# One DMA transpose for two units of layer 2's attention, and a negated masked sum in layer 4's

## The chip, the core and the metric

The kernel runs on 1 core of a Trainium2 chip, in one launch. The time is the device time of that core in microseconds (us): the median of three executions, and beside them one execution under the profiler, from which every row below is taken.

## The reference, cut to what matters

The program is a chain of eight layers over x, 4 x 256 tokens of 256 numbers: x = x + tanh(g) * f(layernorm(x)). Layers 0, 1, 3, 5 and 7 are feed-forward or expert layers, 6 is a product in a simulated 8-bit format. The change touches the two attention layers, 2 and 4.

Layer 2 is a cross attention of 16 heads of 16 columns. All 1024 tokens form one sequence, and the probabilities are rounded to 255 steps:

```python
q = _fq_sym(q, axis=-1); k = _fq_sym(k, axis=-1); v = _fq_sym(v, axis=2)
attn = jnp.einsum('bhqd,bhkd->bhqk', q, k)
attn = jax.nn.softmax(attn.astype(jnp.float32), axis=-1)
attn = _fq_unsigned(attn, axis=-1)
out = jnp.einsum('bhqk,bhkd->bhqd', attn, v)
```

Layer 4 is a self attention of 32 heads of 8 columns within each of the 4 batches (256 x 256 scores), with a mask that is added to the scores, and a second attention to an adapter whose result is added:

```python
scores = jnp.einsum('bhqd,bhkd->bhqk', q, k) * inv_sqrt_d
scores = scores + attention_mask
scores = jnp.maximum(scores, jnp.finfo(scores.dtype).min)
w = jax.nn.softmax(scores.astype(jnp.float32), axis=-1).astype(q.dtype)
attn_output = jnp.einsum('bhqk,bhkd->bhqd', w, v)
a_scores = jnp.tanh(gate) * jax.nn.softmax(a_scores.astype(jnp.float32), axis=-1).astype(q.dtype)
attn_output = attn_output + jnp.einsum('bhqk,bhkd->bhqd', a_scores, a_v)
```

## The kernel before, in words

Each engine has its own program, written out by hand in the order in which it is to run, and semaphores join them. G[2, ...] and G[4, ...] are the counters of the two attention layers.

**Layer 2.** The work is cut into 128 units, n = 0 to 127: 4 groups g of 4 heads, and in each group 32 units v, one head and one tile of 128 queries each. A unit goes through five stations:

- TensorE, scores(n) (line 1502): two products of 512 columns into one of three pairs of PSUM banks (S2_BUFS = 3).
- VectorE, maximum(g, s, v) (line 2594): one pass over the 1024 scores, whose accumulated minimum is the bias of the exponential. Its full-size output is not used by anybody; it goes to ffbuf.
- ScalarE (line 1900): the exponential, rounded to 16-bit integers, into one of five buffers p2 (P2_BUFS = 5), with the row's sum.
- SyncE, turn_probabilities2 (lines 632 to 639): one DMA transpose for each unit, 128 x 1024 numbers of 2 bytes, into one of six buffers p2_t (P2T_BUFS = 6), two of them in each of xt_hi and xt_lo.
- TensorE, values(n) (lines 1507 to 1517): eight products with the turned probabilities, into bank 6 or 7.

TensorE's loop at unit n (lines 1531 to 1540) waits for exponential n, issues scores(n + 3), then values(n - 4) (P2_LAG = 4), and at v = 8 and 16 turns the next group's queries and keys (turn_group, line 1492) into the bank that the group before has left. ScalarE copies the turned ones out at v = 10 and 18 (line 1886). VectorE normalises the group before at v = P2_LAG + 3 = 7 (lines 2603 and 2606). GpSimd stages the next group's operands (stage, line 901) after the last values of the group before. ScalarE may write p2[n % 5] only when the transpose of unit n - 5 has landed (semaphores land5), and SyncE may issue into p2_t[n % 6] only when values(n - 6) are done. Behind the transposes SyncE's queue holds the loads of expert weights for layer 3.

**Layer 4.** Again 128 units: 8 groups of 4 heads, 16 units u each (a tile of queries and a pair of heads). TensorE's scores (line 1567) go to banks 0 to 3. On VectorE, maxima(n) (lines 2667 and 2673) takes the adapter's maximum, then for each head one pass that adds the mask, writes the sum to masked and accumulates its maximum into small[:, 0]. ScalarE's exp_bias (line 1950) makes from the two maxima of a unit the two biases, minus the maximum plus ln 1024 (ln_ps); then two exponentials (line 1962) write p4. The probabilities are split in a high and a low half of 16 bits: the high half is cast on GpSimd (line 994), for each fourth unit on ScalarE (line 1972), the low half is always subtracted on GpSimd (line 996). SyncE turns two units with one DMA transpose of 2048 columns (line 676), beside transposes of staged heads (line 651) and of queries (line 660). The adapter's own exponentials follow on ScalarE seven units later (lines 1943 and 1944), their low half on VectorE (line 2704). ScalarE may write p4 for unit n only when the low half of unit n - 3 is done.

The two lines of the bias, and the buffers of layer 2:

```python
nc.scalar.activation(small[:, 1, c:c + 2], small[:, 0, c:c + 2], ACT.Identity, scale=-1.0,
                     bias=ln_ps[:, :]).then_inc(G[4, "nb"], 1)
...
p2_f = [ag[:, n * T:(n + 1) * T] for n in (12, 13, 14, 8, 11)]
p2_t = [xt_hi[:, 0, :], xt_hi[:, 1, :], xt_lo[:, 0, :], xt_lo[:, 1, :],
        ag[:, 2 * T:3 * T], ag[:, 5 * T:6 * T]]
```

ag is a part of the tensor arena, which is the name that the profile shows for p2, for the staged and turned operands and for p4.

## Time and profile before

| what | value |
| --- | --- |
| three executions | 1346.86, 1346.95 and 1350.3 us, median 1346.95 |
| profiled execution: its own time | 1353.6 us |
| profiled execution: span | 1351.5 us |
| busy in the span: TensorE, VectorE, ScalarE, GpSimd | 79%, 79%, 56%, 55% |
| layer 2's attention, first score pass to last landing | 364 to 553 us |
| layer 4's attention, first mask pass to last product | 773 to 1063 us |

The span runs from the first to the last instruction of the profiled execution; its own time has 2.1 us more around it. PE is TensorE, PEld its weight loads, DVE VectorE, ACT ScalarE, POOL GpSimd, and SPq the queue of DMA instructions that SyncE issues; SyncE has no column of busy time. A row of busy time by stretch has the stretch, its length, then busy us (and the number of instructions) of PE, PEld, DVE, ACT and POOL, the granted share of TensorE's clock, the mean busy share of the 16 DMA engines and the GB/s that they moved. A row of a timeline gives start and length in us, and in brackets how long the engine stood idle before it and whose result ended that.

### The profile page before, as it was taken

The page shows a single profiled execution, that of the slowest core. Times are in us where ns is not written, and L with a number is a line of the kernel's source. Part 1 is how long each engine was busy: PE and PEld are TensorE (multiplying, and loading weights), DVE is VectorE, ACT ScalarE, POOL GpSimd, SP SyncE. Part 2 cuts the span into 40 slices and gives each one's busy share as a digit, 9 for nine tenths or more (in the row PEclk, how much of TensorE's full clock was granted, in tenths as well). Part 3 has the DMA queues.
Part 4 walks back from the last instruction along what each step waited for, and adds up shares of the span by engine and source line. Part 5 has one row for each costly group of instructions (what it writes and reads, how often), then busy time and mean ns, then how long its engine had stood idle before and what let it go on. Part 6 is the DMA issues. An engine that isn't in the chain of part 4 may idle for free.

```text
span 1351.5 us, 30740 instructions
## 1 busy us (share of the span) xinstructions
PE 1069.7 (79%) x11431; PEld 709.7 (53%) x11431; DVE 1071.8 (79%) x2451; ACT 757.5 (56%) x1506; POOL 744.4 (55%) x831
## 2 busy tenths in 40 slices
PE   5840599990699998559998638888889899997998
PEld 3530498970333332437886415556556655653565
DVE  7989476657898899587886799999999576669784
ACT  4437333330498898324442449999999443335432
POOL 4797677756101230013343369999999747771461
PEclk8965799996755555758999955555555699997999
DMA  9952365543098999426873249899998311110000
GB/s 357 404 223 82 94 127 124 130 137 94 23 178 187 187 184 184 100 67 171 221 201 102 55 93 163 156 155 169 158 159 150 81 44 58 48 48 24 24 25 32
DMA packets 399875, 176.32 MB, mean 130 GB/s; under 512 B 362864, under 2 KB 381552, under 8 KB 397296
## 3 DMA queue, kind: packets, MB, share of 16 engines
q1 hardware_dynamic: 393632, 158.79, 50.9%
q0 software_dynamic: 4800, 13.11, 3.3%
q10 hardware_dynamic: 1296, 2.48, 0.6%
q8 instruction: 90, 1.47, 0.5%
q14 instruction: 57, 0.47, 0.2%
HBM read 63.04 MB, written 22.81 MB: 64 GB/s over the span
## 4 chain that ended last, share of the span: by engine, by line
PE 37%; DVE 22%; POOL 15%; issue 9%; ACT 8%; DMA 7%; SPq 1%; ACTq 0%; POOLq 0%; DVEq 0%
PE s_all L1091 23%; PE bank L1091 4%; ACT arena L1900 3%; DMA xt_lo<-arena 3%; POOL ffbuf L863 2%; POOL c_lo L996 2%; POOL c_hi L996 2%; POOL arena L996 2%; PE s_all L1502 2%; PE s_all L1309 1%; PE s_all L1098 1%; DVE stats L2061 1%; PE bank L1309 1%; ACT arena L1753 1%; DVE arena L2251 1%
## 5 line engine op out<-in xcount | busy, mean ns | idle before, releaser
L1091 PE MATMUL s_all<-xt_hi,arena 128*96 128x128 f16 (+2 forms) x1448 | 202.3, 277 | 11.0 <-DVE xt_lo L2082 5.3
L2594 DVE CUSTOM_DVE_ANT_0 ffbuf<-s_all,small 128x1024 f32<-128x1024 f32 x128 | 162.8, 1283 | 14.5 <-PE s_all L1502 14.4
L1900 ACT ACTIVATE arena<-s_all,small 128x1024 int16<-128x1024 f32 x128 | 153.8, 1203 | 14.7 <-DMA xt_lo<-arena 8.5
L1502 PE MATMUL s_all<-arena 32*128 32x512 f16 x256 | 130.1, 610 | 12.4 <-ACT arena L1900 11.2
L1091 PEld LDWEIGHTS s_all<-xt_hi,arena 128*128 128x128 f16 (+1 forms) x1448 | 105.1, 106 | 61.6 <-DVE xt_lo L2082 6.0
L888 POOL DMA_INDIRECT arena<-rows,slot_misc x24 | 28.0, 1168 | 177.8 <-DVE slot_misc L2228 174.1
L783 POOL TENSOR_TENSOR arena<-arena,ws_col 128x768 f16<-128x768 f32 (+1 forms) x36 | 50.4, 1399 | 137.2 <-PE bank L1091 130.2
L1098 PE MATMUL s_all<-zeros 128*128 128x512 f16 x124 | 38.6, 474 | 109.6 <-DVE moments L2067 59.0
L1962 ACT ACTIVATE arena<-ffbuf,small 128x256 f32<-128x256 f32 x256 | 115.4, 504 | 0.3
L1567 PE MATMUL s_all<-arena 32*128 32x256 f16 x512 | 85.4, 399 | 36.6 <-DVE small L2673 33.3
L1091 PE MATMUL s_all<-arena 128*96 128x96 f16 (+4 forms) x1260 | 104.3, 249 | 5.4 <-DVE arena L2432 3.2
L1091 PEld LDWEIGHTS s_all<-arena 128*96 128x96 f16 (+4 forms) x1260 | 85.3, 116 | 26.8 <-issue 9.2
L1091 PE MATMUL bank<-arena 128*128 128x9 f16 (+1 forms) x1200 | 85.4, 209 | 17.1 <-DMA arena<-c_hi 8.3
L2432 DVE TENSOR_TENSOR arena<-ffbuf,arena 128x512 f16<-128x512 f32 x72 | 75.2, 1045 | 29.8 <-ACT arena L1792 29.6
L1091 PEld LDWEIGHTS bank<-arena 128*128 128x128 f16 x1200 | 67.9, 103 | 58.5 <-issue 20.2
L2673 DVE CUSTOM_DVE_ANT_0 ffbuf<-s_all,ffbuf 128x256 f32<-128x256 f32 x256 | 97.0, 415 | 0.0
L2667 DVE TENSOR_REDUCE small<-s_all 128x2 f32<-128x512 f32 x128 | 87.1, 681 | 7.7 <-PE s_all L1567 7.5
L1785 ACT ACTIVATE ffbuf<-s_all 128x512 f32<-128x512 f32 x72 | 42.6, 592 | 88.8 <-PE s_all L1091 88.8
L1792 ACT ACTIVATE arena<-ffbuf 128x512 f16<-128x512 f32 x72 | 45.3, 629 | 83.7 <-DVE ffbuf L2426 83.7
L1091 PE MATMUL s_all<-xt_lo,arena 128*128 128x512 f16 (+2 forms) x472 | 90.2, 307 | 0.6 <-DMA xt_lo<-slots 0.6
L2426 DVE SCALAR_TENSOR_TENSOR ffbuf<-s_all,ffbuf 128x512 f32<-128x512 f32 x72 | 49.5, 688 | 51.8 <-ACT ffbuf L1785 51.6
L1618 PE MATMUL s_all<-arena 32*128 32x256 f16 x256 | 77.2, 403 | 8.7 <-DMA arena<-arena 3.6
(415 smaller groups left out, 2853.7 us busy)
## 6 DMA issues: line engine op xcount, KB each, us to landing
arena<-in_w_pairs SPq DMA_DIRECT2D x16, 1024.0 KB, 9.8
arena<-in_w_experts SPq DMA_DIRECT2D x48, 320.0 KB, 4.4
arena<-in_w_blocks SPq DMA_DIRECT2D x36, 384.0 KB, 3.0
slots<-zeros SPq DMA_DIRECT2D x1, 8064.0 KB, 32.2
outs<-xn SPq DMA_DIRECT2D x63, 128.0 KB, 2.0
arena<-arena SPq DMA_TRANSPOSE x133, 3.1
arena<-in_w_attn SPq DMA_DIRECT2D x4, 512.0 KB, 10.1
x<-in_x_in SPq DMA_DIRECT2D x2, 512.0 KB, 4.6
```

The costliest lines, as they stand in the source:

```text
L996: nc.gpsimd.tensor_tensor(hl[:, HALF:2 * HALF], p, hl[:, 0:HALF], ALU.subtract).then_inc(a4_lo, 1)
L1091: m = nc.tensor.matmul(outp, lhs, rhs, start=(first and n == 0), stop=(last and n == len(steps) - 1), skip_group_check=True)
L1098: nc.tensor.matmul(bank[3][:, :], zeros16[:, 0:P], zeros16[:, :], start=True, stop=True, skip_group_check=True)
L1502: m = nc.tensor.matmul(bank[2 * (n % S2_BUFS) + h][:, :], turned[s][0][r:r + 32, i * P:(i + 1) * P], turned[s][1][r:r + 32, h * HALF:(h + ...
L1567: return nc.tensor.matmul(bank[2 * (n % 2) + h][:, a_ * S:(a_ + 1) * S], q_t[r:r + 32, i * P:(i + 1) * P], (k_t, ak_t)[a_][r:r + 32, b * S ...
L1618: return nc.tensor.matmul(bank[4 + k % 2][:, kt * S:(kt + 1) * S], turned[s][2][r:r + 32, j * P:(j + 1) * P], q2_t[m % 2][r:r + 32, :], st ...
L1900: nc.scalar.activation(p2[n % P2_BUFS], s2[n % S2_BUFS], ACT.Exp, bias=small[:, 1, s * L2_UNITS + v:s * L2_UNITS + v + 1], scale=scale_g[s ...
L1962: m = nc.scalar.activation(p4[n % P4_BUFS][:, h, :], masked[:, n % 2, h, :], ACT.Exp, bias=small[:, 1, c:c + 1], scale=1.0)
L2432: nc.vector.tensor_tensor(hid_lo[:, h, :], hid[:, h, :], hid_hi[:, h, :], ALU.subtract).then_inc(s_hl, 1)
L2594: nc.vector.tensor_tensor_reduce(out=ffbuf[:, n % 2 * T:(n % 2 + 1) * T], in0=s2[(g * L2_UNITS + v) % S2_BUFS], in1=log_step[:, i, g * HPG ...
L2667: nc.vector.tensor_reduce(small[:, 0, c + 32:c + 34], s2_all[:, 2 * (n % 2):2 * (n % 2) + 2, S:2 * S], AX.X, ALU.max)
L2673: m = nc.vector.tensor_tensor_reduce(out=masked[:, n % 2, h, :], in0=bank[2 * (n % 2) + h][:, 0:S], in1=mask_sb[:, b, q, :], scale=1.0, sc ...
```

## The change

In layer 2, p2_pair has three buffers of two units each and p2t_pair four; SyncE waits for two exponentials and issues one transpose of 2048 columns, with semaphore land5 for each pair. TensorE's values stand six units behind instead of four, the turning of the next group moves from v = 8 and 16 to 12 and 18, ScalarE's copies from 10 and 18 to 14 and 20, and VectorE's normalising from 7 to 9 (through P2_LAG + 3). The staged and turned operands of this layer get a layout of their own (staging2, turned2), VectorE's unused output goes to unused2, and two of the four targets lie in ffbuf. In layer 4, VectorE's pass multiplies the masked sum by -1 and accumulates a minimum straight into small[:, 1]; ScalarE's exponential takes scale -1.0 and that minimum as its bias; exp_bias and the constant ln 1024 are gone, so the probabilities are no longer multiplied by 1024 (their row's sum is not either).

```diff
@@ -111,7 +111,6 @@
 VS = 16.0
-PS = 1024.0
 MAGIC = 1.5 * 2.0 ** 23
@@ -126,9 +125,9 @@
 S2_BUFS = 3
-P2_BUFS = 5
-P2T_BUFS = 6
-P2_LAG = 4
+P2_PAIRS = 3
+P2T_PAIRS = 4
+P2_LAG = 6
 P2_SCALE = 2.0 ** 24
@@ -289,12 +288,15 @@
         turned = [[ag[:, (6 + 3 * s + n) * T:(7 + 3 * s + n) * T] for n in range(3)] for s in range(2)]
+        staging2 = [[ag[:, (2 * s + n) * T:(2 * s + n + 1) * T].rearrange("p (t h c) -> p t h c", t=NT, h=HPG)
+                     for s in range(2)] for n in range(2)]
+        turned2 = [[ag[:, (4 + 2 * s + n) * T:(5 + 2 * s + n) * T] for n in range(2)] for s in range(2)]
         v2_st = ag[:, 15 * T:16 * T].rearrange("p (s t c) -> p s t c", s=2, t=NT)
 
-        p2 = [ag[:, n * T:(n + 1) * T].bitcast(I16) for n in (12, 13, 14, 8, 11)]
-        p2_f = [ag[:, n * T:(n + 1) * T] for n in (12, 13, 14, 8, 11)]
-        p2_t = [xt_hi[:, 0, :], xt_hi[:, 1, :], xt_lo[:, 0, :], xt_lo[:, 1, :],
-                ag[:, 2 * T:3 * T], ag[:, 5 * T:6 * T]]
+        p2_pair = [ag[:, n * T:(n + 2) * T] for n in (8, 10, 12)]
+        p2t_pair = [xt_hi[:, :, :].rearrange("p a t -> p (a t)"), xt_lo[:, :, :].rearrange("p a t -> p (a t)"),
+                    ffbuf[:, T:2 * T].bitcast(F16), ffbuf[:, 2 * T:3 * T].bitcast(F16)]
+        unused2 = [ffbuf[:, 0:T], region[:, 2 * R + R // 2:3 * R]]
 
@@ -309,7 +311,6 @@
         pa_hl = [y[:, k, 0:T] for y in (aw_hi, aw_lo) for k in range(KT)]
-        ln_ps = sb("ln_ps", [P, 1])
         VC = L4_DIM + 1
@@ -506,7 +507,7 @@
         a4_apv = sem("a4_apv")
-        land5 = [sem(f"land5{j}") for j in range(P2_BUFS)]
+        land5 = [sem(f"land5{j}") for j in range(XT1_BUFS)]
 
@@ -631,12 +632,12 @@
 
-                for n in range(L2_ALL):
-                    sp.wait_ge(G[2, "exp"], n + 1)
-                    if n >= P2T_BUFS:
-                        sp.wait_ge(G[2, "pv"], n + 1 - P2T_BUFS)
-                    sp.dma_start(p2_t[n % P2T_BUFS].rearrange("p (k q) -> p k q", k=NT), p2_f[n % P2_BUFS],
-                                 transpose=True).then_inc(land5[n % P2_BUFS], 16)
+                for j in range(L2_ALL // 2):
+                    sp.wait_ge(G[2, "exp"], 2 * j + 2)
+                    if j >= P2T_PAIRS:
+                        sp.wait_ge(G[2, "pv"], 2 * (j - P2T_PAIRS) + 2)
+                    sp.dma_start(p2t_pair[j % P2T_PAIRS].rearrange("p (k q) -> p k q", k=2 * NT), p2_pair[j % P2_PAIRS],
+                                 transpose=True).then_inc(land5[j % P2_PAIRS], 16)
 
@@ -902,7 +903,7 @@
                     kv = kn[:, :, c].rearrange("p t (h d) -> p t h d", h=HPG)
-                    q_st, k_st = staging[0][s], staging[1][s]
+                    q_st, k_st = staging2[0][s], staging2[1][s]
                     if not peeled:
@@ -1490,7 +1491,7 @@
                         m = nc.tensor.transpose(bank16[b][:, i * P:(i + 1) * P],
-                                                staging[n][s][:, i, :, :].rearrange("p h c -> p (h c)"), ident16[:, :])
+                                                staging2[n][s][:, i, :, :].rearrange("p h c -> p (h c)"), ident16[:, :])
                     m.then_inc(G[2, "tp"], 1)
@@ -1499,19 +1500,20 @@
                     for h in range(2):
-                        m = nc.tensor.matmul(bank[2 * (n % S2_BUFS) + h][:, :], turned[s][0][r:r + 32, i * P:(i + 1) * P],
-                                             turned[s][1][r:r + 32, h * HALF:(h + 1) * HALF], start=True, stop=True)
+                        m = nc.tensor.matmul(bank[2 * (n % S2_BUFS) + h][:, :], turned2[s][0][r:r + 32, i * P:(i + 1) * P],
+                                             turned2[s][1][r:r + 32, h * HALF:(h + 1) * HALF], start=True, stop=True)
                     m.then_inc(G[2, "s"], 1)
                     s, h, i = g % 2, v // NT, v % NT
-                    pe.wait_ge(land5[n % P2_BUFS], landed1(n % P2_BUFS) + n // P2_BUFS * 16 + 16)
+                    j, first = n // 2, n % 2 * T
+                    pe.wait_ge(land5[j % P2_PAIRS], landed1(j % P2_PAIRS) + j // P2_PAIRS * 16 + 16)
                     if v == 0 and g < 2:
                         m = nc.tensor.matmul(bank[6 + g % 2][:, i * 64 + h * 16:i * 64 + (h + 1) * 16],
-                                             p2_t[n % P2T_BUFS][:, k * P:(k + 1) * P],
+                                             p2t_pair[j % P2T_PAIRS][:, first + k * P:first + (k + 1) * P],
                                              v2_st[:, s, k, h * 16:(h + 1) * 16],
@@ -1534,8 +1536,8 @@
                         values(n - P2_LAG)
-                    if g + 1 < L2_GROUPS and v in (8, 16):
-                        turn_group(g + 1, 1 - g % 2, v // 8 - 1)
+                    if g + 1 < L2_GROUPS and v in (12, 18):
+                        turn_group(g + 1, 1 - g % 2, v // 18)
                 for n in range(L2_ALL - P2_LAG, L2_ALL):
@@ -1883,27 +1885,28 @@
                     act.wait_ge(G[2, "tp"], g * 2 + (n + 1))
-                    nc.scalar.activation(turned[s][n], bank16[6 + g % 2], ACT.Copy).then_inc(G[2, "te"], 1)
+                    nc.scalar.activation(turned2[s][n], bank16[6 + g % 2], ACT.Copy).then_inc(G[2, "te"], 1)
 
                 act.wait_ge(G[2, "tp"], 1)
-                nc.scalar.activation(turned[0][1], bank16[6], ACT.Copy).then_inc(G[2, "te"], 1)
+                nc.scalar.activation(turned2[0][1], bank16[6], ACT.Copy).then_inc(G[2, "te"], 1)
                 context4(6, 7)
                 act.wait_ge(G[2, "tp"], 2)
-                nc.scalar.activation(turned[0][0], bank16[7], ACT.Copy).then_inc(G[2, "te"], 1)
+                nc.scalar.activation(turned2[0][0], bank16[7], ACT.Copy).then_inc(G[2, "te"], 1)
                 for n in range(L2_ALL):
                     act.wait_ge(G[2, "nb"], n + 1)
-                    if n >= P2_BUFS:
-                        act.wait_ge(land5[n % P2_BUFS], landed1(n % P2_BUFS) + n // P2_BUFS * 16)
-
-                    nc.scalar.activation(p2[n % P2_BUFS], s2[n % S2_BUFS], ACT.Exp,
+                    j, first = n // 2, n % 2 * T
+                    if j >= P2_PAIRS:
+                        act.wait_ge(land5[j % P2_PAIRS], landed1(j % P2_PAIRS) + j // P2_PAIRS * 16)
+
+                    nc.scalar.activation(p2_pair[j % P2_PAIRS][:, first:first + T].bitcast(I16), s2[n % S2_BUFS], ACT.Exp,
                                          bias=small[:, 1, s * L2_UNITS + v:s * L2_UNITS + v + 1],
                                          ).then_inc(G[2, "exp"], 1)
-                    if g + 1 < L2_GROUPS and v in (10, 18):
-                        copy_group(g + 1, 1 - s, v // 8 - 1)
+                    if g + 1 < L2_GROUPS and v in (14, 20):
+                        copy_group(g + 1, 1 - s, v // 20)
                 output_projection(2)
@@ -1944,26 +1947,17 @@
 
-                def exp_bias(n):
-                    c = n // L4_UNITS % 2 * 64 + 2 * (n % L4_UNITS)
-                    act.wait_ge(G[4, "chain"], n + 1)
-                    nc.scalar.activation(small[:, 1, c:c + 2], small[:, 0, c:c + 2], ACT.Identity, scale=-1.0,
-                                         bias=ln_ps[:, :]).then_inc(G[4, "nb"], 1)
-
-                exp_bias(0)
                 for n in range(L4_ALL + ADAPTER_LAG):
                         g, u = n // L4_UNITS, n % L4_UNITS
-                        act.wait_ge(G[4, "nb"], n + 1)
+                        act.wait_ge(G[4, "chain"], n + 1)
                         if n >= P4_BUFS:
                             m = nc.scalar.activation(p4[n % P4_BUFS][:, h, :], masked[:, n % 2, h, :], ACT.Exp,
-                                                     bias=small[:, 1, c:c + 1], scale=1.0)
+                                                     bias=small[:, 1, c:c + 1], scale=-1.0)
                         m.then_inc(G[4, "exp"], 1)
-                        if n + 1 < L4_ALL:
-                            exp_bias(n + 1)
                     if n < L4_ALL and act_casts(n):
@@ -2568,7 +2562,7 @@
                         for o_ in (0, L2_DIM):
-                            m = nc.vector.tensor_scalar(staging[0][0][:, :, :, o_:o_ + L2_DIM], v, -MAGIC, None, ALU.add)
+                            m = nc.vector.tensor_scalar(staging2[0][0][:, :, :, o_:o_ + L2_DIM], v, -MAGIC, None, ALU.add)
                         m.then_inc(a2_q0, 1)
@@ -2591,7 +2585,7 @@
                         dve.wait_ge(G[2, "nb"], n - 1)
-                    nc.vector.tensor_tensor_reduce(out=ffbuf[:, n % 2 * T:(n % 2 + 1) * T], in0=s2[(g * L2_UNITS + v) % S2_BUFS],
+                    nc.vector.tensor_tensor_reduce(out=unused2[n % 2], in0=s2[(g * L2_UNITS + v) % S2_BUFS],
                                                    in1=log_step[:, i, g * HPG + h:g * HPG + h + 1].broadcast_to([P, T]),
@@ -2672,9 +2666,9 @@
                                                            in0=bank[2 * (n % 2) + h][:, 0:S],
-                                                           in1=mask_sb[:, b, q, :], scale=1.0, scalar=F32_MIN,
-                                                           op0=ALU.add, op1=ALU.max,
-                                                           accum_out=small[:, 0, c + h:c + h + 1])
+                                                           in1=mask_sb[:, b, q, :], scale=-1.0, scalar=-F32_MIN,
+                                                           op0=ALU.add, op1=ALU.min,
+                                                           accum_out=small[:, 1, c + h:c + h + 1])
                     m.then_inc(G[4, "chain"], 1)
@@ -2808,7 +2802,6 @@
             nc.vector.memset(eps[:, :], EPS)
-            nc.vector.memset(ln_ps[:, :], float(np.log(PS)))
             nc.vector.memset(weights[:, :, :], 0.0)
             dve.wait_ge(s_setup, 1)
```

## Rows read from the trace of the kernel before

**Rows 1.** Busy time by stretch: in layer 2, in layer 4, in layer 2's start.
```profile
364.00:548.00 184.00, 166.68 (x1294) 55.95 (x1291) 165.93 (x264) 167.22 (x263) 27.93 (x33) 0.51 0.93 180
805.00:911.00 106.00, 91.09 (x1473) 62.21 (x1470) 99.81 (x318) 103.85 (x262) 101.78 (x163) 0.50 0.89 157
366.00:386.00 20.00, 18.16 (x118) 5.47 (x118) 19.05 (x31) 19.89 (x32) 1.07 (x2) 0.50 0.82 171
```

**Rows 2.** Timeline of SyncE's queue in layer 2: start, length, instruction, how many.
```profile
366.98 2.59 SPq L638 DMA_TRANSPOSE xt_hi<-arena  x2
...
375.40 2.60 SPq L638 DMA_TRANSPOSE xt_hi<-arena  x2
378.10 2.61 SPq L638 DMA_TRANSPOSE xt_lo<-arena  x2
...
546.93 4.15 SPq L638 DMA_TRANSPOSE xt_hi<-arena  x2
```

**Rows 3.** VectorE's score pass: its line in all, and its timeline at two places.
```profile
L2594 DVE CUSTOM_DVE_ANT_0 ffbuf<-s_all,small x128: 1274/1284/1286, 364.3 to 543.3; 128x1024 f32<-128x1024 f32 x128
...
384.10 1.28 DVE L2594 CUSTOM_DVE_ANT_0 ffbuf<-s_all,small 128x1024 f32<-128x1024 f32 x1
...
389.20 1.28 DVE L2594 CUSTOM_DVE_ANT_0 ffbuf<-s_all,small 128x1024 f32<-128x1024 f32 x1
...
391.34 1.28 DVE L2594 CUSTOM_DVE_ANT_0 ffbuf<-s_all,small 128x1024 f32<-128x1024 f32 x1 [0.85 <-PE s_all L1502]
...
417.94 1.29 DVE L2594 CUSTOM_DVE_ANT_0 ffbuf<-s_all,small 128x1024 f32<-128x1024 f32 x1
...
420.14 1.27 DVE L2594 CUSTOM_DVE_ANT_0 ffbuf<-s_all,small 128x1024 f32<-128x1024 f32 x1
```

**Rows 4.** Waits in layer 2, 364 to 550: us in total, times, longest.
```profile
DVE ffbuf L2594 <- PE s_all L1502: 14.4, 15, 2.3
...
ACT arena L1900 <- DMA xt_lo<-arena: 8.5, 8, 3.0
```

**Rows 5.** The chain that ended last, at the end of layer 2.
```profile
544.65 1.29 ACT arena L1900 x2
...
549.83 2.84 DMA xt_hi<-arena
552.72 0.40 PE bank L1513 x8
```

**Rows 6.** Layer 4: ScalarE's bias line, and GpSimd's waits from 805 to 1050.
```profile
L1950 ACT ACTIVATE small<-small,ln_ps x128: 279/293/325, 773.8 to 1046.9; 128x2 f32<-128x2 f32 x128
...
POOL c_hi L994 <- DMA arena<-c_hi: 2.9, 2, 1.9
POOL c_lo L994 <- ACT arena L1962: 0.8, 2, 0.5
POOL c_hi L994 <- ACT arena L1962: 0.3, 1, 0.3
```

**Rows 7.** Transposes by line (issue ns min/median/max): 1024, 256 and 2048 columns; landing.
```profile
L638 SPq DMA_TRANSPOSE xt_lo<-arena x42: 1247/1259/2923, 369.6 to 542.9; - x42
...
DMA to landing us min/median/max: 2.7/2.8/5.8
...
L660 SPq DMA_TRANSPOSE arena<-arena x32: 1167/1196/2357, 785.8 to 1049.7; - x32
...
L676 SPq DMA_TRANSPOSE arena<-arena x11: 1317/1686/3797, 796.3 to 1047.0; - x11
...
DMA to landing us min/median/max: 3.7/4.5/7.0
```

**Rows 8.** Layer 4's pairs one by one (issued at 796.25, 825.62, 1005.92): us to landing.
```profile
arena<-arena SPq DMA_TRANSPOSE x1, 3.8
...
xt_hi<-arena SPq DMA_TRANSPOSE x1, 5.5
...
arena<-c_hi SPq DMA_TRANSPOSE x1, 6.1
```

## The prediction

> **What bounds the kernel now.** I read the busy time by stretch first. Layer 2's attention, 364 to 548 us, has VectorE, ScalarE and TensorE at 90% and more and the 16 DMA engines at 0.93; layer 4's, 805 to 911 us of it shown, has VectorE at 94%, ScalarE at 98% and GpSimd at 96% [rows 1]. Shares don't say which of them is waited for, so I went on to the queues.
>
> In layer 2 it is SyncE, which is in no busy column. Its queue issues 128 transposes of 1024 columns, shown two to a row: a row takes 2.61 us and the next starts 2.70 us after it, so one transpose costs SyncE 1.35 us, and from the first issue to the end of the last there is no pause, 366.98 to 551.08 us or 184.1 us [rows 2]. Of this 64 x 2.70 = 172.8 us is the ordinary rate; the other 11.3 us lies in the longer rows, 11 of which take 2.9 us or more, as the last does with 4.15. VectorE's pass over one unit's scores starts every 1.275 us where nothing holds it (384.10 to 389.20 us, four steps), so SyncE is 0.075 us a unit slower and falls behind for good [rows 3]. The arrears show in the waits: ScalarE stands 8.5 us for a landing before it may overwrite a buffer, and VectorE 14.4 us for TensorE's scores, which come after ScalarE's exponential [rows 4]. At the end the last exponential is done at 545.94 us, and the last transpose lands only at 549.83 + 2.84 = 552.67 us [rows 5].
>
> In layer 4 ScalarE's bias instruction is 128 x 0.293 = 37.5 us [rows 6]. But between 805 and 1050 us GpSimd hardly waits: 2.9 us for landings and 0.8 + 0.3 + 0.3 = 1.4 us for ScalarE [rows 6], where of two such waits of 0.3 one row stands. GpSimd, with the low halves of the probabilities, sets the pace there.
>
> **The change, layer 2.** Sums are against the profiled execution (1353.6 us, span 1351.5); the median of the runs, 1346.95, is 6.65 lower, and I take the gain off both alike.
>
> Issue: 128 transposes become 64 of 2048 columns. Pairs of that size are issued in layer 4 (line 676): 1.32 us at least, 1.69 in the median, against 1.26 for 1024 columns and 1.20 for 256 [rows 7]. Per pair of units SyncE then needs 1.3 to 1.7 us, up to 3.8 when hit, of 2.55: it is no longer late. The same bytes move.
>
> Pace: what is late next is VectorE's pass with TensorE's scores behind it. Its first pass starts at 364.3 and its last at 543.3, 179.0 us for 127 steps [rows 3]. At 1.275 us that is 161.9. To it come six steps in which TensorE turns the next group's queries or keys first (391.34 - 389.20 - 1.275 = 0.87 each, 5.2) and three with the normalising of a group (420.14 - 417.94 - 1.275 = 0.93 each, 2.8). The change moves these to other units (12 and 18 for 8 and 16, copies at 14 and 20, normalising at 9 for 7) and removes none; GpSimd's staging, which waits for the previous group's last product, has as many steps before the first turn or more. Sum 169.9, gain 9.1 us. TensorE is granted 0.5 of its clock here, the 1.2 GHz level [rows 1]; I take it to stay there, and a rise could only shorten this.
>
> The new wait: ScalarE's exponential of unit 2j+6 waits until pair j has landed (three pair buffers for five single ones). Pair j is issued when unit 2j+1 is done, and four steps lie between, 4 x 1.275 = 5.1 us; before, a single buffer came round after four steps too, for a landing of 2.8. Behind ScalarE's wait stand its further exponentials, then TensorE's scores three units on, then VectorE. Layer 4's pairs land 3.7 us after issue at least, 4.5 in the median [rows 7]; those read from the arena, as the new ones are, took 3.7 to 3.9 us in 11 of the 14 that I looked at one by one, and 5.2 to 5.6 in the other three, when something else held them up [rows 8]. I take 3.8, as near to this source as any row is: no wait in the ordinary pair, and 0.1 to 0.5 us in a hit one. At 11 hits of 0.2 us the loss is 2.2 us; the ends are 0 and, at 0.8 a hit, 9. The Trainium skill (DMA: Bandwidth & Descriptors, section Anatomy of one DMA) fits a GpSimd-issued DMA as 2.0 us fixed plus the bytes at 436 GB/s; as an estimate a pair's extra 256 KB would cost 0.6 us, it would land at 3.4, and the hits would cost nearer 1 us than 2.2. The rows have 3.7 - 2.7 = 1.0 us or more for the extra half, and the sum goes by them.
>
> TensorE's products wait one pair further back (lag 6 for 4): after unit 2j+6 there are over 6 us since the issue, so they wait for less than ScalarE does. SyncE's own wait for a free target of four pairs has eight units' room.
>
> Tail: from the last exponential's end to the last landing is now 552.67 - 545.94 = 6.7 us, since SyncE is behind. Afterwards it is 0.1 + 3.8, and a product group of 0.40 us more follows the last landing, since two units hang on it: 4.3 us, gain 2.4. The expert weight loads behind the transposes on SyncE start earlier by as much and wait for nothing new. VectorE's unused output moves to another buffer in the same memory: nothing.
>
> Layer 2: 9.1 - 2.2 + 2.4 = **9.3 us**.
>
> **The change, layer 4.** 128 bias instructions of 0.293 us go from ScalarE. Hidden behind GpSimd, nearly all of them; if that cover were gone, VectorE with 94% would be next. What can come back is GpSimd's wait for ScalarE, 1.4 us [rows 6], one instruction on the way to GpSimd's first full stretch and one after the last maximum, 0.3 each: **2.0 us**, with 0 and, if the landing waits go too, 4.9 as ends. VectorE's pass takes a minimum for a maximum: the same operation with a minimum, layer 2's, runs 1.28 us for 1024 columns [rows 3], and layer 4's pass is not made longer by any row; I put 0. The memset of the constant is off every path.
>
> Sum: 9.3 + 2.0 = 11.3. 1353.6 - 11.3 = 1342.3 for the profiled execution; 1346.95 - 11.3 = **1335.7 us** for the median.
>
> **Rivals.** *The three pair buffers become the bound (slower).* Place: ScalarE's wait before an exponential. Six units then take the landing plus two exponentials, and each landing time above 5.1 us costs that excess 21 times. For: pairs from another source landed in 6.1 us twice [rows 8], and 7.0 occurs [rows 7]. At 6.1 us: 21 x 1.0 = 21 lost against 9.1, the tail is 6.6 instead of 6.7, layer 4 gives 2: some 10 slower, 1357. It decides from a landing of about 5.6 us on. Against: arena sources at 3.8, and in layer 2 no other transposes come between. 5%.
>
> *The DMA engines are the bound.* They are at 0.93 for 184 us, and pairs may cost them more: layer 4's stretch has 0.89 for 157 GB/s, layer 2's 0.93 for 180, so 10% more busy time per byte [rows 1], 171 x 1.1 = 188 us against 184.1. Less the tail's and layer 4's gains the time would be 1347: no change. Against: where no row is long the share is only 0.82 (366 to 386 us) at SyncE's rate, so VectorE's rate needs 0.82 x 1.35 / 1.275 = 0.87. The Trainium skill (Trainium Kernel Development and Optimization, Key Constraints) says that all queues' DMAs run on the same 16 engines, so that spreading the issue saves issue time alone; by it this rival would hold wherever issue time isn't scarce. Here the trace has issue time scarce, 184.1 of 184.1 us. 7%.
>
> *The pair's issue costs as much as two singles,* so SyncE stays the bound and only layer 4's 2 us come: 1345, no change. Against: 1.20, 1.26, 1.32 us for 256, 1024, 2048 columns [rows 7]; for: medians up to 1.69 and more under load. 4%.
>
> *ScalarE is layer 4's bound after all:* 98% busy. Then the stage shrinks to VectorE's 94%, some 10 us more of the 245: 1326. Against: GpSimd's 4.3 us of waits. 4%.
>
> **How the numbers follow.** The forecast has 80%, the rivals 5, 7, 4 and 4%. A difference under 0.3%, 4 us, can't be told from none here. Within the forecast, the worst cost of the hits with nothing from layer 4 leaves 2.5 us, the best is 11.5 + 4.9 = 16.4. So faster takes 76 of its 80 and the last rival, 0.80; the same the 4 left, the second and the third rival, 0.15; slower 0.05. The range runs from 1329, the best case with 1.5 us to spare for the pace, to 1345, the third rival; outside lie the slower rival, the strongest of the last one and parts of the others.
>
> **What would show it.** Right: 64 transposes on line 638's successor, with pauses between them; VectorE's steps at 1.275 us in most of the stage and its passes over in about 172 us; ScalarE's waits for landings under 4 us; last landing about 4 us after the last exponential; in layer 4 no bias instruction, GpSimd's stretch unbroken and as long as before within 2 us, ScalarE idle instead. Wrong: landings over 5.1 us in ordinary pairs, issues of 2.5 us, VectorE slower than 1.275 without a late landing, or a layer 4 that is shorter by far more than 2 us.

## The result and the profile after

The changed kernel takes 1340.85 us (median; 1333.79 to 1342.38) where the kernel before, run beside it, takes 1349.07 (1346.86 to 1353.89): ratio 0.9932, 95% interval 0.9911 to 0.9953, some 9 us less. A second series gave 0.9909 (0.9888 to 0.9931), some 12 us less. The forecast of 1335.7 is 5.2 us below the first median, and 2.1 of that is its starting point: the kernel before has a median of 1346.95 in the three runs shown ahead of the prediction and of 1349.07 here. The profiled execution took 1341.56 us, with a span of 1339.8 (1351.5 before).

The first place to look is SyncE's queue in layer 2, as [rows 2]: start, length, instruction, how many.

```profile
367.30 1.59 SPq L639 DMA_TRANSPOSE xt_hi<-arena  x1
369.84 1.32 SPq L639 DMA_TRANSPOSE xt_lo<-arena  x1
372.25 4.79 SPq L639 DMA_TRANSPOSE ffbuf<-arena  x2
377.33 1.64 SPq L639 DMA_TRANSPOSE xt_hi<-arena  x1
...
535.16 5.85 SPq L639 DMA_TRANSPOSE ffbuf<-arena  x2
541.06 2.00 SPq L692 DMA_DIRECT2D arena<-in_w_experts  x4
```

Where one row before started 0.1 us after the end of the one ahead of it, the queue now stands still: 367.30 + 1.59 = 368.89, and the next pair starts at 369.84. SyncE is no longer late; it waits for the exponentials. The line as a whole, with the durations in ns (min/median/max), who waited for it, and the landing:

```profile
L639 SPq DMA_TRANSPOSE ffbuf<-arena x32: 1594/1660/3802, 372.3 to 537.7; - x32
L639 SPq DMA_TRANSPOSE xt_hi<-arena x16: 1578/1588/3610, 367.3 to 530.1; - x16
L639 SPq DMA_TRANSPOSE xt_lo<-arena x16: 1317/1317/2136, 369.8 to 532.6; - x16
...
  ACT arena L1903: 3.5, 5
...
DMA to landing us min/median/max: 3.6/3.8/6.2
```

A pair costs SyncE 1.3 to 1.7 us at the median of the 2.55 that two units take, up to 3.8 at worst, and lands in 3.8 at the median, both as the prediction took them. ScalarE waits 3.5 us for landings in all. VectorE's score pass, as [rows 3], first to last in either of its two targets:

```profile
L2588 DVE CUSTOM_DVE_ANT_0 ffbuf<-s_all,small x64: 1276/1284/1285, 363.4 to 533.8; 128x1024 f32<-128x1024 f32 x64
L2588 DVE CUSTOM_DVE_ANT_0 arena<-s_all,small x64: 1279/1284/1285, 364.7 to 535.1; 128x1024 f32<-128x1024 f32 x64
```

The passes take 535.1 - 363.4 = 171.6 us (the timeline has 363.45 and 535.06) for 179.0. The waits in layer 2, as [rows 4]:

```profile
DVE ffbuf L2588 <- PE s_all L1503: 5.1, 6, 0.8
...
DVE arena L2588 <- PE s_all L1503: 2.4, 5, 0.9
ACT arena L1903 <- DMA ffbuf<-arena: 2.0, 2, 1.1
...
ACT arena L1903 <- DMA xt_hi<-arena: 1.0, 2, 0.6
ACT arena L1903 <- DMA xt_lo<-arena: 0.4, 1, 0.4
```

VectorE's wait for scores has halved, 5.1 + 2.4 = 7.5 us for 14.4. The chain at the end of layer 2, as [rows 5]:

```profile
536.22 1.47 ACT arena L1903 x3
537.69 0.02 issue
537.71 5.38 DMA ffbuf<-arena
543.09 0.05 issue
543.13 0.61 PE bank L1515 x16
```

The last landing comes 543.09 - 537.69 = 5.4 us after the last exponential (6.7 before): a gain of 1.3. Two units now hang on it, so the products behind it take 0.61 us for 0.40; with them, as the forecast counted, the gain is 1.1 us, where 2.4 was forecast (1.4 in a second profile of the same kernel). The busy time, as [rows 1], in layer 2 and in layer 4's stretch, moved by 7 us:

```profile
363.00:547.00 184.00, 168.18 (x1332) 58.47 (x1333) 166.83 (x267) 167.65 (x264) 27.91 (x33) 0.50 0.98 191
798.00:904.00 106.00, 87.36 (x1471) 61.27 (x1470) 99.52 (x322) 97.91 (x211) 101.78 (x163) 0.50 0.89 157
```

In layer 4 ScalarE's 103.85 us of work fell to 97.91; GpSimd's 101.78 and VectorE's share stayed. GpSimd's waits there, 798 to 1040 us, as [rows 6], are down to two:

```profile
POOL c_lo L995 <- ACT arena L1958: 0.5, 1, 0.5
POOL arena L995 <- ACT arena L1958: 0.4, 1, 0.4
```

By stage, in the profiled executions of all kernels that were run (us; score passes: first start to last start; tail: end of the last exponential to the start of the last product; layer 3: from there to the first masked pass; layer 4: that to the end of the last low half):

| kernel | score passes | tail | layer 3 | layer 4 |
|---|---|---|---|---|
| before | 179.0 | 7.0 | 220.1 | 277.7 |
| changed, first / second | 171.6 / 170.8 | 5.9 / 5.6 | 222.6 / 217.9 | 272.7 / 274.0 |
| layer 2's part alone | 171.8 | 5.8 | 222.7 | 278.1 |
| layer 4's part alone | 177.3 | 6.9 | 221.9 | 274.0 |
| pairs as two singles | 179.8 | 7.2 | 222.5 | 276.9 |
| before, 64 casts | 179.2 | 7.0 | 220.3 | 282.5 |
| changed, four pair buffers | 169.2 | 6.0 | 224.2 | 273.9 |
| changed, last pair split | 171.0 | 5.1 | 220.4 | 273.7 |
| changed, 64 casts | 171.2 | 5.6 | 222.3 | 271.2 |
| changed, 48 casts | 171.5 | 5.7 | 221.5 | 269.8 |
| the three edits together | 169.2 | 4.8 | 223.1 | 271.2 |
| changed, half the products | 167.8 | 5.1 | 222.5 | 272.6 |

Two profiles alone would have told that layer 3 gives back 2.5 us. The same changed kernel profiled twice has 222.6 and 217.9 there, so layer 3 says nothing about the change.

### The profile page after: what moved, and what is told of

The parts are those of the page before. It is cut to its first block, busy times and chain, and to the rows that moved or that the text cites. A ratio compares the mean times of both kernels' runs of the same rounds, so it can differ in the third digit from the quotient of the medians.

```text
span 1339.8 us, 30484 instructions
## 1 busy us (share of the span) xinstructions
PE 1065.4 (80%) x11431; PEld 706.8 (53%) x11431; DVE 1070.4 (80%) x2450; ACT 739.2 (55%) x1378; POOL 740.1 (55%) x831
## 4 chain that ended last, share of the span: by engine, by line
PE 36%; DVE 23%; POOL 17%; issue 11%; ACT 7%; DMA 5%; SPq 0%; ACTq 0%; POOLq 0%; DVEq 0%
PE s_all L1092 24%; PE bank L1092 4%; ACT arena L1903 3%; POOL c_lo L997 3%; POOL arena L997 3%; POOL c_hi L997 3%; POOL ffbuf L864 2%; PE s_all L1310 2%; DMA ffbuf<-arena 1%; PE bank L1310 1%; DVE xt_lo L2076 1%; DVE ffbuf L2420 1%; POOL c_lo L995 1%; DVE stats L2055 1%; ACT arena L1755 1%
## 5 line engine op out<-in xcount | busy, mean ns | idle before, releaser
L1569 PE MATMUL s_all<-arena 32*128 32x256 f16 x512 | 83.4, 400 | 31.1 <-DVE small L2667 27.7
L2588 DVE CUSTOM_DVE_ANT_0 ffbuf<-s_all,small 128x1024 f32<-128x1024 f32 x64 | 82.1, 1284 | 5.1 <-PE s_all L1503 5.1
L2588 DVE CUSTOM_DVE_ANT_0 arena<-s_all,small 128x1024 f32<-128x1024 f32 x64 | 82.2, 1284 | 2.5 <-PE s_all L1503 2.4
```

The lines of the kernel that those rows point to most:

```text
L1569: return nc.tensor.matmul(bank[2 * (n % 2) + h][:, a_ * S:(a_ + 1) * S], q_t[r:r + 32, i * P:(i + 1) * P], (k_t, ak_t)[a_][r:r + 32, b * S ...
L2588: nc.vector.tensor_tensor_reduce(out=unused2[n % 2], in0=s2[(g * L2_UNITS + v) % S2_BUFS], in1=log_step[:, i, g * HPG + h:g * HPG + h + 1] ...
```

## The experiments

**Either part alone.** In the changed kernel layer 4's lines go back to what they were; in the kernel before only layer 4's lines change:

```diff
-in1=mask_sb[:, b, q, :], scale=-1.0, scalar=-F32_MIN, op0=ALU.add, op1=ALU.min, accum_out=small[:, 1, ...]
+in1=mask_sb[:, b, q, :], scale=1.0, scalar=F32_MIN, op0=ALU.add, op1=ALU.max, accum_out=small[:, 0, ...]
...
+                        if n + 1 < L4_ALL:
+                            exp_bias(n + 1)
```

> The change without its layer 4 part: the pairs of layer 2 stay, the biases and the maximum of before return. Theory (the two parts add, and each stage has its own bound: SyncE's issue in layer 2, GpSimd with its waits in layer 4): layer 2 from the first score pass to the last landing takes 179.6 us as in the changed kernel (188.3 before), layer 4 from the first masked pass to the last low half 277.7 us as before; in all 8 to 9 us under the kernel before, ratio 0.9935. Rival 1 (layer 4's 5 us come from somewhere else, such as when the transfers of the stage fall after an earlier layer 2): layer 4 takes 273 us here too, in all 12 to 14 us under before less what layer 3 loses, ratio 0.991. Rival 2 (the freed time of layer 2 is given back in layer 3, which took 2.7 us longer): ratio 0.9955, and layer 3 is again 2 to 3 us longer than the 220.4 of before.

> The kernel before with layer 4's part alone: no bias instructions, the minimum for the maximum. Theory (GpSimd sets layer 4's pace; it gets back the waits it had, those for ScalarE and those for landings, 4.3 us in all, and no more): layer 4 272 to 274 us against 277.7, GpSimd's stretch without gaps, in all 4 to 5 us under before, ratio 0.9965; layer 2 unchanged at 188.3. The prediction's own size, 2.0 us, would be ratio 0.9985. Rival (ScalarE was layer 4's bound, and the 37.5 us of bias instructions are what pays): layer 4 would be shorter by 10 us and more, ratio 0.992. Second rival (layer 4's 5 us in the changed kernel came with layer 2's part): layer 4 stays at 277 to 278, ratio 1.000.

Layer 2's part: ratio 0.993 (0.9899 to 0.996), layer 2 as short as in the changed kernel, layer 4 as long as before (278.1), which drops the first rival; the second rests on layer 3's 222.7, which the second profile of the changed kernel took away. Layer 4's part: ratio 0.9965 (0.9947 to 0.9984), layer 4 at 274.0, as the theory had it, and far from the 10 us of the rival with ScalarE. GpSimd's waits there, 800 to 1041 us:

```profile
POOL c_hi L992 <- DMA arena<-c_hi: 1.7, 1, 1.7
```

All its waits for ScalarE in this view are gone, and of the landing waits 1.7 of 2.9 us is left. The edit takes both work from ScalarE and one hand-over from the way between the mask pass and the exponential; which of the two gave the waits back was not told apart. The two ratios multiply to 0.9895; the change itself has 0.9932 and, beside the second group of runs, 0.9909, within the intervals of the parts.

> The changed kernel once more, beside the others of this series. If the parts add (0.9930 for layer 2's part alone and 0.9965 for layer 4's alone), the ratio is 0.9895; if the first measurement of the change, 0.9932, stands, one part costs the other some 5 us. Theory: the parts add within the intervals, so 0.990 to 0.993.

It came out at 0.9909, inside the theory's range.

**The pair issued as two singles,** with everything else of layer 2's part in place and layer 4 as before:

```diff
-sp.dma_start(p2t_pair[...].rearrange("p (k q) -> p k q", k=2 * NT), p2_pair[...], transpose=True).then_inc(land5[...], 16)
+for h in range(2):
+    sp.dma_start(p2t_pair[...][:, h * T:(h + 1) * T].rearrange("p (k q) -> p k q", k=NT), p2_pair[...][:, h * T:(h + 1) * T], transpose=True).then_inc(land5[...], 16)
```

> As the run with layer 2's part alone, with the pair buffers, lag 6 and the moved turns, but each pair is issued as two transposes of 1024 columns instead of one of 2048. Theory (SyncE's issue is what bound layer 2): SyncE again has 128 x 1.35 us and more, so layer 2's first pass to last landing is 186 to 193 us against 188.3 before, the queue has no pause, and the time is that of before or slower, ratio 0.999 to 1.004; slower rather than same, because two transposes land later than one. Rival (what paid is the deeper lag, the larger buffers and the moved turns, and not the number of issues): layer 2 at 180 us, ratio 0.9935 like the run with pairs.

Ratio 1.0002 (0.9982 to 1.0022): the whole gain of layer 2 is gone (score passes 179.8), with the buffers, the lag and the moved turns in place. Its queue, start and length:

```profile
478.94 2.60 SPq L642 DMA_TRANSPOSE xt_hi<-arena  x2
481.64 2.61 SPq L642 DMA_TRANSPOSE xt_lo<-arena  x2
484.35 5.53 SPq L642 DMA_TRANSPOSE ffbuf<-arena  x4
489.98 2.97 SPq L642 DMA_TRANSPOSE xt_hi<-arena  x2
```

The rows follow each other at 0.1 us again (the whole stage has five pauses more, of 0.4 to 0.6 us), and 478.94 to 489.98 is 11.04 us for eight transposes, 1.38 each. The number of issues was the bound.

**A fourth pair buffer:**

```diff
-P2_PAIRS = 3
+P2_PAIRS = 4
...
+                  [region[:, 3 * R + R // 2:4 * R].bitcast(F16)]
```

> The changed kernel with a fourth pair buffer in layer 2 (in memory that is free there), so that ScalarE's exponential waits for a landing two units later. Theory (the hits of long landings, 5.4 to 6.2 us in 9 of 64 pairs, reach VectorE only through ScalarE's waits of 3.4 us in all): those waits go to 0, the score passes from first to last take 169 to 171 us against 171.6, in all 1 to 3 us under the change, which a measurement can hardly tell. Rival (ScalarE's wait was hidden by VectorE, whose own pass of 1.27 us sets the pace): the waits go and the passes take the same 171.6. Second rival (TensorE's products, which wait for the same landings, pass them on to its scores): VectorE still waits as long for the scores, 5 us, and nothing changes.

The score passes fall to 169.2 us, and no row of ScalarE's waits in layer 2 names a landing any more; the rivals, by which nothing would change, fall. The table has 170.8 to 171.8 in the six profiles with three buffers and all products, and 169.2 in both with four. So the price of the three buffers was 1.6 to 2.6 us, 2.4 against the first profile of the change. The ratio, 0.9891 (0.9865 to 0.9917), can't be told from the change's 0.9909.

**Half of the products.** TensorE multiplies four of a unit's eight blocks of keys:

```diff
-                    for k in range(NT):
+                    for k in range(NT // 2):
```

> The changed kernel with 4 of the 8 value products of each unit in layer 2 left out (the sum over the keys then covers half of them). What it measures: which work brings the long pair issues (2.7 to 3.8 us for 1.6, ten of 64, each with one 16 KB packet of the q8 instruction queue inside or just before its transfer, eleven such packets in the stage). Theory (q8 brings TensorE's instructions: 90 packets in the whole run for 22,862 TensorE instructions, 254 each; the transposes stand still while a packet is fetched): TensorE has 12 instructions a unit for 20, so 6 to 7 packets in the stage and 6 or 7 long issues, further apart (27 us for 16.5). Rival (the long issues are SyncE's or a matter of time, and the packet is another engine's): 10 or 11 of either as before. On the pace: if VectorE's own pass of 1.27 us sets it, as the prediction has it, the score passes still take 169 us or more, shorter only by the hits; if TensorE did, they would fall by 10 us and more.

Two things were asked of it. The first is what the ten long landings are (over 5.1 us, the room that the prediction gave them). One of them in the changed kernel, 420.5 to 427 us, in 40 slices (busy tenths of the DMA engines, GB/s), and what the queues moved:

```profile
DMA  9999500099999000000000009999999999999999
GB/s 296 284 296 281 98 0 0 0 164 252 274 198 11 0 0 0 0 0 0 6 9 9 9 11 263 288 291 290 290 290 290 290 269 295 285 296 284 293 279 295
...
q1 hardware_dynamic: 4307, 1.09, 118.7%
q8 instruction: 1, 0.02, 1.7%
...
xt_hi<-arena SPq DMA_TRANSPOSE x1, 5.7
```

The transfer all but stops for eleven slices, 1.8 us, in the middle; SyncE's issue of it takes 3.44 us. In the same window lies one 16 KB packet of the instruction queue q8, and it takes as long: 1.7% of 16 engines' 6.5 us is 1.8 us. The transposes' own packets (q1) count 118.7% of the window, though little moves in 14 of its 40 slices: packets that stand still count as busy. In the whole stage there are eleven such packets; with half the products there are seven, as expected (all the traffic from 359 to 535 us):

```profile
q8 instruction: 7, 0.11, 0.2%
```

The packets follow TensorE's instruction count, so they bring TensorE's code. Of the long issues (over 2.6 us) nine and seven were seen in the two profiles of the changed kernel, and two here, fewer than the six or seven expected; of the long landings, ten and nine, and five here. A packet makes a landing or an issue long only where the two meet.

The second is the pace. VectorE's steps in the changed kernel, start and length:

```profile
385.74 1.28 DVE L2588 CUSTOM_DVE_ANT_0 arena<-s_all,small 128x1024 f32<-128x1024 f32 x1
...
387.01 1.28 DVE L2588 CUSTOM_DVE_ANT_0 ffbuf<-s_all,small 128x1024 f32<-128x1024 f32 x1
```

and with half the products:

```profile
508.39 1.28 DVE L2588 CUSTOM_DVE_ANT_0 ffbuf<-s_all,small 128x1024 f32<-128x1024 f32 x1
...
509.60 1.28 DVE L2588 CUSTOM_DVE_ANT_0 arena<-s_all,small 128x1024 f32<-128x1024 f32 x1
...
510.81 1.28 DVE L2588 CUSTOM_DVE_ANT_0 ffbuf<-s_all,small 128x1024 f32<-128x1024 f32 x1
...
512.13 1.28 DVE L2588 CUSTOM_DVE_ANT_0 arena<-s_all,small 128x1024 f32<-128x1024 f32 x1
```

The instruction has the same length, 1.28, but its step is 1.21 us in two of three cases, for 1.27: the records of neighbouring instructions overlap. So 1.27 is not VectorE's own pace, as the prediction had it. The trace of before shows it too: from 420.14 in [rows 3], behind the normalising, where VectorE is late and the scores lie ready, the steps are 1.20:

```profile
421.34 1.28 DVE L2594 CUSTOM_DVE_ANT_0 ffbuf<-s_all,small 128x1024 f32<-128x1024 f32 x1
...
422.54 1.28 DVE L2594 CUSTOM_DVE_ANT_0 ffbuf<-s_all,small 128x1024 f32<-128x1024 f32 x1
```

The pace of 1.27 is TensorE's, which the chain of the kernel with the last pair split shows late in the stage:

```profile
525.01 0.96 PE s_all L1511 x2
525.98 0.31 PE bank L1526 x8
526.29 0.96 PE s_all L1511 x2
```

Two score products, 0.96, and eight value products, 0.31, are 1.27 us, at a granted clock of 0.50, the 1.2 GHz level. Leaving four out takes some 0.16 us off TensorE (an estimate, half of the 0.31), but the step follows only in part: 512.13 - 508.39 is 3.74 us for three steps, 1.25 each, since every third is 1.32. So another limit lies just below TensorE's. The three steps are about what an exponential, two score products and a pass take one after the other on one of the three bank pairs; that is argued, not tested. The expectation asked for a fall of 10 us if TensorE set the pace and none beyond the hits if VectorE did; neither came. The passes fell from 171.6 to 167.8, about the 127 x 0.025 = 3.2 us of the shorter step and a little for fewer hits, and the steps, not the sum, decide it.

**The last pair as two singles:**

```diff
+                    for h in range(2):
+                        sp.wait_ge(G[2, "exp"], 2 * j + 1 + h)
+                        sp.dma_start(p2t_pair[...][:, h * T:(h + 1) * T]..., p2_pair[...][:, h * T:(h + 1) * T], transpose=True)
```

> The changed kernel, but layer 2's last pair is turned as two transposes of 1024 columns, the first issued when unit 126 is done, the second 1.3 us later when 127 is. Theory (the tail is the landing of the last transfer, and a pair's lands later than a single's: 3.8 for 2.8 us without a hit, 5.4 to 6.2 hit): from the last exponential to the last product 3.3 to 4.3 us where the change has 5.9 and 5.6, a gain of 1.5 to 2.5. Rival (the packet of instructions that hits the last transfer falls at that place of the program and delays a single as much): 5.5 us again, no gain.

The theory's 3.3 to 4.3 us fall: the tail is 5.1, still 0.8 and 0.5 below the change's two profiles. The last single lands 4.8 us after the last exponential:

```profile
538.73 1.47 ACT arena L1914 x3
...
540.85 4.16 DMA ffbuf<-arena
545.01 0.05 issue
545.06 0.39 PE bank L1526 x8
```

545.01 - 540.20 = 4.8, some 0.5 us better than a pair. In every kernel that was run a packet of TensorE's code falls at this place of the program, among the last transposes and before the last landing; the rival has the place right, but a single still gained a little there, where the rival had no gain.

**ScalarE's free time.** If GpSimd is layer 4's bound, what the biases freed pays only when GpSimd gives work away. ScalarE makes 64 or 48 of the 128 high halves instead of 32:

```diff
 def act_casts(n):
-    return n % 4 == 3
+    return n % 2 == 1
```

(for 48: n % 8 in 2, 5, 7; the counts that GpSimd waits for follow).

> The changed kernel, and ScalarE makes the high half (the cast to fp16) of every second unit in layer 4 instead of every fourth, which takes 32 casts of 0.61 us from GpSimd (19.5 us) and gives them to ScalarE (which had 17.4 us of gaps in the stage after the change). Theory (GpSimd sets the pace of layer 4, so the time that the biases freed on ScalarE pays only when something is taken off GpSimd): layer 4 falls from 272.7 by 6 to 12 us until VectorE at 94% or ScalarE is the bound; in all 15 to 20 us under the kernel before, ratio 0.987. Rival (VectorE already sets layer 4's pace after the change, as the late part of the stage's chain of waits has it): layer 4 stays within 2 us of 272.7, ratio 0.993, that of the change. Second rival (ScalarE becomes the bound, 242.8 us busy and 20 to 27 us more): slower than the change by 2 to 5 us, ratio 0.995 to 0.997.

> The kernel before (biases and all), and ScalarE casts every second unit in layer 4 instead of every fourth. Theory (with the biases ScalarE has 6.9 us of gaps in 245, so 32 casts of 0.5 us more than it can give make it the bound; the change's layer 4 part was worth 4 us alone, but it is what made this move possible): ScalarE needs 238 + 16 = 254 us, layer 4 is 8 to 10 us longer than 277.7, ratio 1.005 to 1.008. Rival (GpSimd's casts are what bounds layer 4 whatever ScalarE does): layer 4 5 us shorter or more, ratio 0.996 or less.

> The changed kernel, and ScalarE casts three units of eight in layer 4 (48 casts) instead of one of four (32) or, as in the run before this series, one of two (64). Theory (after the change GpSimd is the bound with 0.6 us of gaps in 240 us of its full stretch while ScalarE has 17.4; with 64 casts ScalarE is the bound with 0.4 us of gaps while GpSimd has 16.4; so between them both have room): GpSimd 240 - 16 x 0.61 = 230 us, ScalarE 223 + 16 x 0.5 = 231, VectorE 227 busy; the stretch goes to 230 to 234 us, layer 4 from 272.7 to 263 to 267, in all 6 to 9 us under the change, ratio 0.984 to 0.987. Rival (VectorE, 13 us of gaps that no run closed, with its own hand-overs is the bound in all of these): layer 4 stays at 270 to 272, ratio 0.990 to 0.992.

64 casts in the changed kernel: 0.9885 (0.9855 to 0.9914), layer 4 at 271.2. The same in the kernel before: 1.0023 (1.0004 to 1.0042), layer 4 at 282.5, 4.8 longer, about half the expected size. 48 casts: 0.9862 (0.9835 to 0.9889), layer 4 at 269.8. The busy time of VectorE, ScalarE and GpSimd (third to fifth sum) in the main stretch, in the order before, before with 64 casts, changed, 64 casts, 48 casts:

```profile
805.00:1050.00 245.00, 211.53 (x3457) 147.34 (x3454) 226.79 (x721) 237.97 (x597) 230.31 (x360) 0.50 0.92 158
```

```profile
805.00:1055.00 250.00, 224.83 (x3442) 151.22 (x3439) 222.55 (x716) 249.97 (x623) 213.06 (x329) 0.50 0.90 154
```

```profile
798.00:1038.00 240.00, 206.23 (x3430) 145.06 (x3430) 224.03 (x720) 221.30 (x477) 229.60 (x360) 0.50 0.90 160
```

```profile
797.00:1035.00 238.00, 213.68 (x3442) 148.20 (x3439) 220.27 (x716) 235.43 (x506) 213.24 (x329) 0.50 0.95 162
```

```profile
792.00:1029.00 237.00, 206.72 (x3431) 145.39 (x3431) 222.59 (x718) 227.01 (x491) 220.88 (x343) 0.50 0.96 162
```

With the biases, 64 casts leave ScalarE without a gap (249.97 of 250) and the kernel slower. Without them, ScalarE has 18.7 us free; at 64 casts it is the bound itself (235.43 of 238), and at 48 no engine is. Layer 4 still went down by only 2.9 us and more (269.8 for 272.7 and 274.0), not by the 6 to 10 expected, and with 64 casts by 1.5 and 2.8, not by 6 to 12. By the stage's length both runs are nearer to their rivals with VectorE (within 2 us, and 270 to 272), by the ratio to their theories. With 48 casts the rows of VectorE's waits have 6.0 us for TensorE's scores and GpSimd's have 3.2 for landings; which of them sets the rest was not told apart.

**The edits together:** 48 casts, four pair buffers, the last pair split.

> The changed kernel with three edits together: 48 casts on ScalarE, the fourth pair buffer, the split last pair. Theory (they lie in different stages or after each other and add): 2.9 us from layer 4, 1.6 from the score passes, 1.5 to 2.5 from the tail, 6 to 7 us under the change, ratio 0.984 to 0.987. Rival (the fourth buffer's and the split's gains were jitter): the ratio of the 48 casts alone, 0.986 or more.

Ratio 0.9887 (0.9848 to 0.9926): the score passes and the tail have their gains (169.2, 4.8), layer 4 has 271.2 where the 48 casts alone had 269.8, and the measurement doesn't tell the run from the 48 casts alone; the 0.984 to 0.987 expected were missed. The 48 casts alone, at 0.9862, have the lowest ratio of all and beat the kernel before beyond doubt; that they beat the change rests on 0.9862 against 0.9909 and 0.9932, and on 2.9 to 4.2 us less in layer 4, of which the run with all three edits has 1.5 to 2.8.

## Why the prediction came out as it did

- **SyncE's issue bounds layer 2**: shown by the two singles. Its price for a pair (1.3 to 1.7 us) and the landing (3.8) stood as taken. The Trainium skill's fit (DMA: Bandwidth & Descriptors, section Anatomy of one DMA) gave 3.4 as an estimate; the fastest of 64 took 3.6, so the rows were the better source.
- **The pace**: 169.9 us without hits was forecast; four buffers, which take the hits away, gave 169.2. The number was right and its owner wrong: the step of 1.275 us was put down to VectorE's pass, which can go at 1.20, and TensorE's 0.96 + 0.31 sets it. The number held because the change leaves TensorE's work as it is.
- **The hits**: 2.2 us forecast, 1.6 to 2.6 measured with the fourth buffer. Ten and nine landings, not eleven, were long, and they are not chance: TensorE's code is being loaded.
- **The tail** is the term that was mis-sized in layer 2: 2.4 us of gain, 1.1 and 1.4 measured. The forecast took an unhit landing, 3.8, for the last pair, while [rows 2] end in a long row, 4.15: a code packet fell among the last transposes before, and it still does. Layer 2 gained 7.4 + 1.1 = 8.5 us by the first profile and 8.2 + 1.4 = 9.6 by the second, for 9.3.
- **Layer 4** was mis-sized too: 2.0 us forecast, about 4.0 measured (272.7, 274.0, 274.0, 273.9 with the edit; 277.7, 278.1, 276.9 without), near the end of 4.9. GpSimd is the bound, as argued; of its 4.3 us of waits, for ScalarE and for landings alike, 0.9 and 1.6 are left in the two profiles of the change (798 to 1040 us) and 1.7 with layer 4's part alone. The forecast counted on those for ScalarE and had those for landings only as its end. It also left out nine gaps of 0.12 us in the trace of before, 1.1 us, each too small for the rows that it read.
- **The sum**: 11.3 forecast; 8.5 + 5.0 by the first pair of profiles, and 9 to 12 by the two ratios. That it fits so well is in part luck: the tail gave some 1 us less than forecast and layer 4 some 2 us more, and the two nearly cancel.
- **The rivals.** Three buffers as the bound: they cost 1.6 to 2.6 us, not 21, since only ten landings were late. The DMA engines as the bound: 8.5 us came, and the engines moved more in less time, with a share of 0.98 and 191 GB/s where it was 0.93 and 180. The Trainium skill (Trainium Kernel Development and Optimization, section Key Constraints) says that issuing from several engines saves the issue time alone; no run here issues from several, but issue time is what was scarce, 2.6 us for two singles and 1.3 to 1.7 for a pair. The prediction's 0.87 for that share was wrong, and harmless: a transfer that stands still in a code load counts as busy, and with fewer loads the share was 0.93 at 198 GB/s (363 to 528 us, half the products). An issue as dear as two: 1.66 us at the median in the dearest of the three targets, for 2.6. ScalarE as layer 4's bound: 37.5 us of work taken off it gave 4.

## What to carry to other kernels

A queue that issues without a pause can be the bound even though it has no busy column; the cure is fewer, larger transfers, and the proof is the same kernel with the transfers cut in two again. A step time read from a quiet stretch is a good number for a forecast, but it doesn't tell whose it is: the engine's record may be longer than its step, so add up each engine's work for one unit, and look where the engine is late and its input lies ready. Work taken off an engine that isn't the bound gave back only the bound's small waits here, 4 us for 37.5; some more came when the bound handed work to it, with 48 casts rather than 64, and far less than the free time suggested.

## What the hardware showed that was not expected

- TensorE's code comes in 16 KB packets over the DMA engines, 90 of them for 22,862 TensorE instructions (11,431 products and as many weight loads), 254 each. Where one meets a transpose, the transfer all but stops, for 1.8 us in the case shown, and SyncE's issue takes up to 3.8 us for 1.6. The Trainium skill (Runtime: NRT & Kernel Launch, section Instruction fetch mechanics) has an engine's code come in blocks of 16 KiB, 256 instructions, and calls the cost mostly hidden; the block agrees with the 254 here. The cost is not hidden from the transpose that it meets, and TensorE's only pause in the window shown, 0.78 us, is put down to ScalarE. In a loop written out over 128 units that is one packet per 16.5 us, and with 12 instructions a unit for 20 two issues were long instead of nine and seven, and five landings instead of ten and nine.
- The DMA engines' busy share rose from 0.93 to 0.98 while the stage became shorter; here it was no measure of room left.
